# A transformer kernel whose second FFN weights are made ternary at the end of the mix

### Which function is being tuned?

```python
def ternary0(w):                       # first FFN, hidden 640
    m = max(mean(abs(w)), 1e-5)
    return m * where(w > 0.7*m, 1, where(w < -0.7*m, -1, 0))

def ternary1(w):                       # second FFN, hidden 1024
    return clip(round(w / max(mean(abs(w)), 1e-8)), -1, 1)

ffn0 = lambda x: square(relu(x @ ternary0(w_fc).T)) @ ternary0(w_proj).T
ffn1 = lambda x: gelu(x @ ternary1(w1).T + b1) @ ternary1(w2).T + b2
x = x + 0.5 * ffn0(layernorm(x))
x = x + attention0(layernorm(x))       # 16 heads
x = x + 0.5 * ffn0(layernorm(x))
x = x + 0.5 * ffn1(layernorm(x))
x = x + attention1(layernorm(x))       # 32 heads, 8 of K and V, causal
x = x + 0.5 * ffn1(layernorm(x))
```

### What does the change do?

The second FFN's two matrices are no longer loaded at the start but when the last half of the mix has read its part of QA, into that memory; they are summed (ScalarE and VectorE one each) and made ternary in the last half. The high parts of the projection weights are split inside the first FFN (the first matrix) and ahead of the projection's loop (the others), the low parts in the first FFN's last group and after the projection's groups. The projection's groups are normalised one further ahead, and its loops are unrolled. At the start GpSimd runs the first reciprocal root ahead of most semaphore credits and clearing, and ScalarE takes one of the first FFN's two sums. Core of the diff:

```diff
+def ahead(g):
+    return 1 if g == 0 else 0
 # SyncE
-            for n, (w, dst, _) in enumerate(quant):
-                load(w, dst, (ffn_w_in if n < 2 else ffn1_w_in))
+            for w, dst, _ in quant[:2]:
+                load(w, dst, ffn_w_in)
...
+            sp.wait_ge(s["a_full"], phases[2]["a_full"] + 8 * (MIXES - 1) + 2)
+            for w, dst, _ in quant[2:]:
+                load(w, dst, ffn1_w_in)
 # TensorE, projection
-                        if t == 1 and not last:
+                        if t == ahead(g) and not last:
                             transposes(k, g + 1)
 # TensorE, mix, after score(w, par, 3)
+                    if not ahead:
+                        pe.wait_ge(sums_1_ready, 2)
+                        pe.matmul(B[:, 0:2], ones[:, :], sums[:, 2:4], start=True, stop=True).then_inc(tot_ready, 1)
 # ScalarE, first FFN and projection
+                    for g in range(GROUPS - 1):
+                        group(g, False)
+                        if g == 1:
+                            weights_high(0)
...
-                        if t == 2 and not last:
+                        if t == ahead(g) and not last:
                             split_high(k, g + 1, 1 - par)
...
+                for n in range(1, 4):
+                    weights_high(n)
 # ScalarE, mix, last half but one
+                    elif ahead:
+                        act.wait_ge(ffn1_w_in, 16 * 2)
+                        nc.scalar.activation(KA[:, 0:4096].bitcast(F32), landing[id(fc1)], ACT.Abs,
+                                             accum_out=sums[:, 2:3]).then_inc(sums_1_ready, 1)
 # ScalarE, start
-            act.wait_ge(ffn1_w_in, 16 * 2)
-            for n, (_, src, _) in enumerate(quant[2:]):
-                act.wait_ge(sums_1_ready, n)
-                nc.scalar.activation(work[:, 3072:5120], src, ACT.Abs, accum_out=sums[:, n + 2:n + 3]).then_inc(sums_1_ready, 1)
-            act.wait_ge(w_in, 16 * 6)
-            for n, (_, src, dst) in enumerate(split):
-                ...
+            apart_row(0)
+            act.wait_ge(ffn_w_in, 16 * 2)
+            nc.scalar.activation(AH[:, 0:2560].bitcast(F32), landing[id(down0)], ACT.Abs,
+                                 accum_out=sums[:, 1:2]).then_inc(sums_ready, 1)
+            split_high(phases[0], 0)
+            apart_row(1)
 # VectorE, projection
-                        if t == 0 and left:
-                            normalise(k, g + 1)
-                        if t == 2 and left:
+                        if t == ahead(g) and g + 1 < GROUPS:
+                            if g == 0:
+                                statistics(k, 2)
                             split_low(k, g + 1, 1 - par)
-                        if t == 2 and left > 1:
-                            statistics(k, g + 2)
+                        if t == ahead(g) and g + 2 < GROUPS:
+                            normalise(k, g + 2)
+                        if g == 0 and t == 0:
+                            normalise(k, 1)
+                        if t == 2 and g + 3 < GROUPS:
+                            statistics(k, g + 3)
+                    if g + 1 < GROUPS:
+                        weights_low(g + 1)
...
-                    if k is phases[1]:
-                        weights(g)
 # VectorE, mix, last half
                     maxima(2, 3)
+                    if not ahead:
+                        second_sums()
+                        ternary_first(2)
                     divide(w, 0)
                     maxima(4)
                     low(w, 0)
+                    if not ahead:
+                        ternary_second(2)
...
                     low(w, 1)
+                    if not ahead:
+                        ternary_first(3)
+                        ternary_second(3)
 # VectorE, first FFN
                 for g in range(GROUPS):
                     ffn_group(k, g, GROUPS - 1 - g)
-                weights_low(0)
+                    if g == 2:
+                        weights_low(0)
 # GpSimd
+                        if k is phases[0] and g == 0:
+                            zero(KT, k_zeroed)
...
+            credit(first[:4])
 # constants
+            credit(first[4:])
+            rsqrt(phases[0], 0)
+            credit(name for name in s if name not in first)
+            pool.sem_inc(credited, 1)
```

More of the change, by code:

```diff
@@ L331, in macaron_kernel @@
         aparts_zeroed, aparts_in, sums_1_ready = (sem(k) for k in ("aparts_zeroed", "aparts_in", "sums_1_ready"))
-        low_done = sem("low_done")
+        low_done, credited = sem("low_done"), sem("credited")
         setup_step, high_done, pad_zeroed, pad_ready, v_pad, k_zeroed, out_done = (sem(k) for k in (
@@ L349, in macaron_kernel @@
         landing = {id(fc0): VS[:, 0:1280], id(down0): VS[:, 1280:2560], id(qkv0): VS[:, 2560:4096],
-                   id(fc1): AH[:, :].bitcast(F32), id(down1): AL[:, :].bitcast(F32), id(wo0): QT1[:, :].bitcast(F32)[:, DC * D:],
+                   id(fc1): QA[:, 8192:12288].bitcast(F32), id(down1): QA[:, 12288:16384].bitcast(F32), id(wo0): QT1[:, :].bitcast(F32)[:, DC * D:],
                    id(qkv1): QT2[0][:, :].bitcast(F32)[:, 0:DC * ATTS[1].cols],
@@ L513, in ffn @@
                 if k is phases[0]:
-                    pe.wait_ge(sums_1_ready, 2)
-                    pe.matmul(A[:, 0:2], ones[:, :], sums[:, 2:4], start=True, stop=True).then_inc(tot_ready, 1)
                     pe.wait_ge(up_down_ready, 2)
@@ L539, in group @@
                         mm.then_inc(s["qkv_ready"], 1)
-                        if t == 1 and not last:
+                        if t == ahead(g) and not last:
                             transposes(k, g + 1)
[L543 to L550, removed]
+                for g in range(GROUPS):
+                    group(g, g % 2, g == GROUPS - 1)
             def qk(k):
@@ L953, in _ @@
             transposes(phases[0], 0)
-            pe.wait_ge(sums_ready, 1)
+            pe.wait_ge(sums_ready, 2)
             pe.matmul(C[:, 0:2], ones[:, :], sums[:, 0:2], start=True, stop=True).then_inc(tot_ready, 1)
             pe.wait_ge(up_down_ready, 1)
+            pe.wait_ge(credited, 1)
             for k in phases:
@@ L1001, in ffn @@
                     split_high(k, 0)
-                with act.Fori(0, GROUPS - 1) as g:
-                    group(g, False)
+                if k is phases[0]:
+                    for g in range(GROUPS - 1):
+                        group(g, False)
+                        if g == 1:
+                            weights_high(0)
+                else:
+                    with act.Fori(0, GROUPS - 1) as g:
+                        group(g, False)
                 group(GROUPS - 1, True)
@@ L1021, in group @@
                                              scale=1 / WSCALE).then_inc(s["hi_ready"], 1)
-                        if t == 2 and not last:
+                        if t == ahead(g) and not last:
                             split_high(k, g + 1, 1 - par)
-                if not k.primed:
-                    split_high(k, 0)
+                for n in range(1, 4):
+                    weights_high(n)
                 act.wait_ge(pad_ready, 3)
[L1028 to L1033, removed]
+                for g in range(GROUPS):
+                    group(g, g % 2, g == GROUPS - 1)
             def qk(k):
@@ L1190, in proj, with weights_high @@
                 split_high(k.next, 0)
[L1192 to L1202, removed]
-            act.wait_ge(ffn1_w_in, 16 * 2)
-            for n, (_, src, _) in enumerate(quant[2:]):
-                act.wait_ge(sums_1_ready, n)
-                nc.scalar.activation(work[:, 3072:5120], src, ACT.Abs, accum_out=sums[:, n + 2:n + 3]).then_inc(sums_1_ready, 1)
-            act.wait_ge(w_in, 16 * 6)
-            for n, (_, src, dst) in enumerate(split):
+            def weights_high(n):
+                _, src, dst = split[n]
+                act.wait_ge(w_in, 16 * 6)
                 for high, _, part in widened(n, src, dst):
@@ L1211, in _, with apart_row @@
                 op.then_inc(high_done, 1)
+            def apart_row(n):
+                a, t = ATTS[0], (QA, KA)[n]
+                if n == 0:
+                    act.wait_ge(aparts_in, 16)
+                nc.scalar.activation(view(t, 3 * a.hd, (a.row, NT * a.heads), (1, 2 * NEAR)),
+                                     view(aparts, 2 * n * NEAR, (0, NT * a.heads), (1, 2 * NEAR)),
+                                     ACT.Copy).then_inc(pad_ready, 1)
+            apart_row(0)
[4 more added lines that the diff above has]
+            apart_row(1)
+            act.wait_ge(credited, 1)
             for k in phases:
@@ L1301, in low, with group @@
                         in1=view(dst, at, (row, heads), (1, a.hd)), op0=ALU.mult, op1=ALU.subtract)
-                def group(g, par, left):
+                def group(g, par):
                     for t in range(GT):
@@ L1314, in group @@
                         op.then_inc(s["qkv_free"], 1)
```

(71 more changed lines are left out.)

### What did one profiled run look like?

One profiled execution on the slowest core, in us unless ns is written; L12 is line 12 of the kernel. 1 busy time (PEld: TensorE's weight loads), 2 busy tenths in 40 slices (PEclk: granted clock), 3 DMA queues, 4 the chain that ended last, 5 costly groups with the idle time before them and its releaser, 6 DMA issues.

```text
span 1031.2 us, 24545 instructions
## 1 busy us (share of the span) xinstructions
PE 849.5 (82%) x9844; PEld 501.3 (49%) x9844; DVE 726.5 (70%) x1140; ACT 638.2 (62%) x1210; POOL 119.0 (12%) x203
## 2 busy tenths in 40 slices
PE   2785667899887889876699999999989989887997
PEld 1453345676655555543234444444444444436554
DVE  5577666666644777766968888888888888404674
ACT  6882234555552886643157787788887788751665
POOL 3012360000000422200000000000000000001220
PEclk9899888999998999998559999999999999966999
DMA  8000000000000000002000000000000000000011
GB/s 286 0 1 1 0 1 1 2 0 0 0 2 1 3 1 0 1 1 57 6 2 18 18 18 18 18 18 19 21 19 18 23 8 2 2 1 1 1 41 41
DMA packets 16009, 17.28 MB, mean 17 GB/s; under 512 B 5360, under 2 KB 12016, under 8 KB 15920
## 3 DMA queue, kind: packets, MB, share of 16 engines
q1 hardware_dynamic: 15920, 16.01, 5.4%
HBM read 7.35 MB, written 2.10 MB: 9 GB/s over the span
## 4 chain that ended last, share of the span: by engine, by line
PE 54%; DVE 25%; ACT 11%; issue 5%; SPq 1%; POOL 1%; DMA 1%; DVEq 0%; ACTq 0%; POOLq 0%
PE C L671 13%; DVE NMP L1370 8%; PE C L655 7%; PE B L488 6%; PE C L474 4%; ACT work L1079 4%; PE A L724 3%; PE C L606 3%; DVE work L1266 3%; DVE bn L1221 3%; DVE X L1255 2%; ACT KT L1079 2%; PE C L776 2%; PE C L796 2%; PE A L458 2%
## 5 line engine op out<-in xcount | busy, mean ns | idle before, releaser
L1079 ACT ACTIVATE work<-C 128x512 f32<-128x512 f32 (+1 forms) x428 | 209.6, 561 | 90.9 <-PE C L655 90.8
L1370 DVE TENSOR_REDUCE NMP<-B 128x2 f32<-128x1024 f32 (+4 forms) x160 | 177.9, 1112 | 29.1 <-PE B L637 29.1
L1370 DVE TENSOR_REDUCE NMP<-A 128x2 f32<-128x1024 f32 (+4 forms) x160 | 177.8, 1111 | 19.9 <-PE A L637 19.3
L655 PE MATMUL C<-KA 32*128 32x128 f16 (+3 forms) x1152 | 168.4, 284 | 20.2 <-ACT work L1079 12.4
L655 PEld LDWEIGHTS C<-KA 32*128 32x128 f16 x1152 | 71.8, 95 | 137.9 <-ACT work L1079 84.8
L1079 ACT ACTIVATE KT<-C 128x512 f32<-128x512 f32 (+1 forms) x212 | 105.4, 559 | 32.8 <-PE C L655 32.7
L671 PE MATMUL C<-work,VG 128*32 128x128 f32 (+3 forms) x1536 | 113.7, 411 | 7.9 <-ACT OT L1066 6.3
L474 PE MATMUL C<-work,up_w 128*128 128x512 f16 x416 | 110.6, 388 | 5.4 <-DVE up_w L1619 3.9
L488 PE MATMUL B<-down_w,work 128*128 128x256 f16 x640 | 85.0, 277 | 33.1 <-DVE work L1266 32.4
L488 PEld LDWEIGHTS B<-down_w,work 128*128 128x128 f16 x640 | 60.5, 99 | 65.8 <-DVE work L1266 43.1
L1266 DVE TENSOR_TENSOR work<-work 128x512 f16<-128x512 f32 x80 | 63.2, 806 | 40.2 <-ACT work L993 40.1
(11 more groups left out here) (210 smaller groups left out, 1489.5 us busy)
## 6 DMA issues: line engine op xcount, KB each, us to landing
KA<-QA SPq DMA_DIRECT2D x48, 64.0 KB
KA<-QA SPq DMA_DIRECT2D x96, 32.0 KB
X<-x SPq DMA_DIRECT2D x4, 512.0 KB, 9.3
out<-X SPq DMA_DIRECT2D x4, 512.0 KB, 2.9
AH<-fc SPq DMA_DIRECT2D x1, 1024.0 KB, 8.6
AL<-down SPq DMA_DIRECT2D x1, 1024.0 KB, 10.6
KA<-NMT SPq DMA_DIRECT2D x64, 2.0 KB
VS<-qkv SPq DMA_DIRECT2D x1, 768.0 KB, 8.7
```

The source lines that it names most:

```text
L655: mm = pe.matmul(C[:, o:o + w], keys_of(h, b, kt * P, P), queries_of(h, b, qh * BANK + q, w), start=(n == 0 and SETS[x] not in DIAGONAL), ...
L1079: nc.scalar.activation(PR1[n % 3][:, h * BANK:h * BANK + w], C[:, st % 3 * BANK:st % 3 * BANK + w], ACT.Exp, scale=float(HD1) ** -0.5).the ...
L1370: nc.vector.tensor_reduce(dst, src, AX_X, ALU.max, negate=True).then_inc(s["slot_free"], 1)
```

### What were the times without the change?

| what | value |
|---|---|
| median of 3 runs (lowest to highest) | 1033.72 us (1032.48 to 1035.42) |
| profiled execution, its time / its span | 1032.9 us / 1031.2 us |
| busy over the span: TensorE, VectorE, ScalarE, GpSimd | 82%, 70%, 62%, 12% |
| granted TensorE clock, mean over the span | 0.923 |
| 0 to 28.7 us (setup): TensorE, VectorE, ScalarE busy | 7.5, 14.9, 18.7 us |
| 28.7 to 78 us (first FFN) | 40.5, 33.6, 40.5 us |
| 78 to 141 us (first projection) | 40.5, 43.7, 18.8 us |
| 295 to 312 us (last half of the mix) | 11.6, 4.8, 7.5 us |

### Faster or slower?

Run time went down by 2.6%.

The changed kernel took 1006.31 us (median of 4 runs, 1003.46 to 1007.82) against 1033.11 us of the kernel before in the same comparison (4 runs, 1032.48 to 1035.42). The ratio is 0.9735, with a 95% interval of 0.9712 to 0.9758: faster by 26.8 us. The profiled execution took 1003.46 us with a span of 1001.7 us; it is the fastest of the four, and the other three, at 1006.0 to 1007.8, show a mean granted clock of 0.921 to 0.926 where it shows 0.929.

The account below looks back on a forecast made before the run. ScalarE was to pace the start; the projection took 63 us because groups wait for normalisation, transposes and splits in turn. Gains 9.5 - 2.5 + 3.5 + 13 - 1 = 22.5 us give 1011 us, 1004 to 1019 in 8 of 10 cases.

Parts of the forecast that it names:

- The start, without ScalarE's sums and splits: Start, where ScalarE sets the pace: with sums and splits gone, first Relu near 19 us instead of 28.75, 9.5 us gained.
- The earlier first normalisation: Start: the first normalisation runs before GpSimd's other setup, put at some 1.5 us.
- The first FFN, with two weight splits put into it: First FFN: two inserted weight operations, on ScalarE and VectorE, lose 2.5 us.
- The 1.5 us of the split on ScalarE: First FFN: inserted weight operation of 1.5 us on ScalarE, mostly in its slack.
- The 1.7 us of the one on VectorE: First FFN: inserted weight operation of 1.7 us on VectorE, straight on the chain.
- The first matmul of the projection earlier by 3.5 us: End of first FFN: without the VectorE split there, the projection starts about 3.5 us earlier.
- The projection itself, without the ternary pairs and with groups prepared one further ahead: First projection: about 42 us from first to last tile instead of 56; 13 us gained, not all sure.
- The end of the mix, with the moved ternary work: End of mix: about 10 us of VectorE work falls into idle gaps of 5.0, 2.3 and 5.5 us; 1 us lost.
- The way to be slower that was named: Mix's end: late load or its TensorE sum stalls some 15 us, projection gains nothing: about 1038 us; slower 0.03.

### Why was the prediction right, and where its sum was not?

The forecast was 1011 us (1004 to 1019); 1006.3 was measured. The main cause of the outcome is the first projection, whose stretch from the FFN's last add to the mix fell by 19.5 us, because its groups are prepared one further ahead, the ternary pairs are gone from between them and its first matmul no longer waits for a split; next to it comes the start, 10.3 us. With the start's loads, sums and splits put back alone, the first Relu came at 28.6 us instead of 18.3 and the kernel took 1018.9 us; with the old order of preparing the projection's groups, two pairs of operations of the ternary pairs' shape and the first low split's old place put back together, the stretch came to 63.1 us (44.7 changed, 64.2 before) and the kernel to 1022.3 us.

- **The start, without ScalarE's sums and splits: 9.5 us forecast, 10.3 to 10.4 measured.** The reason given was right: the sums, a wait for the last small load and four splits stood between finished matmuls and the first Relu. The earlier first normalisation, put at 1.5 us, came 2.0 us earlier (7.74 instead of 9.73), and the first hidden matmuls 2.3 us earlier (16.40 instead of 18.74). In the changed kernel the Relu waits for these matmuls, so this seems to be part of the 10.4 us; it was not run alone.
- **The first FFN, with two weight splits put into it: a loss of 2.5 us forecast, 0.5 us gained (46.67 us from VectorE's first low part of hidden values to its last add, 47.18 before).** This is the term that failed, in two steps. The 1.5 us of the split on ScalarE were called mostly hidden and were wholly so: the group after that split took 11.66 us, as before. The 1.7 us of the one on VectorE did lie on the chain: the last group went from 11.03 to 12.69. But the forecast had no term for TensorE's clock. Before, TensorE stood still from 23.7 to 31.5 us, waiting for that Relu, and did the next 5.5 us of matmuls at a granted clock of 0.53; the first group took 12.83 us from low part to add, and takes 10.67 now, at 1.00. That is 2.2 us that the shorter start gave back later. With the sums and splits put back at the start, the clock was 0.59 after a pause of 7.1 us and the group took 12.14, which is 1.5 of the 2.2 us.

Two rows by stretch of the kernel before show it: stretch, its span, busy time and count of TensorE, its weight loads, VectorE, ScalarE and GpSimd, granted clock (0.5 is the level of 1.2 GHz, 1.0 that of 2.4 GHz), DMA share and GB/s.

```profile
23.70:31.53 7.83, 0.00 (x1) 0.00 (x1) 0.69 (x1) 7.71 (x15) 0.67 (x1) 0.67 0.00 0
31.53:37.00 5.47, 5.47 (x22) 3.21 (x23) 2.88 (x6) 4.43 (x8) 0.00 (x0) 0.53 0.00 0
```

And of the kernel after, the same work:

```profile
21.20:31.20 10.00, 9.46 (x66) 6.29 (x67) 7.08 (x19) 8.89 (x16) 6.32 (x8) 1.00 0.00 1
```

The Trainium skill (TensorE: Matmul & The Clock Gate, section "Why this matters for your kernels") says that a long enough idle gap between bursts of matmuls brings the engine back to its lower clock; this trace agrees, with 0.53 after the gap of 7.8 us.

- **The first matmul of the projection earlier by 3.5 us, as the low split no longer holds it back: measured 3.5** (1.6 us ahead of the last add's end instead of 1.9 behind it). Putting this split alone back behind the FFN cost the stretch 4.5 us and gave the FFN 1.7 back, 2.8 us in all by the profiles; the medians of the kernels lie 1.9 us apart, with runs that overlap.
- **The projection itself, without the ternary pairs and with groups prepared one further ahead: 13 us forecast.** From first to last tile on VectorE it takes 40.5 us (42 forecast) instead of 55.3, and from the first matmul to the mix 16.0 us less. The mechanism was right and the term too small by 3 us: its own figures said 14 from tile to tile, 13 were counted and 14.8 measured, and another 1.2 us lie between the first matmul and the first tile. Here too the forecast had nothing for TensorE's clock: before, a tile's twelve matmuls took 3.66, 3.48 and 3.23 us behind the pauses of 3.4 to 4.3 us that the first split and VectorE's work between the groups made, and 1.97 at the full clock. In the whole stretch TensorE was busy for 40.55 us with matmuls that take 36.99 now. The two causes had been named and not sized apart. Put back into the changed kernel, the old order of preparing the groups alone costs the stretch 7.9 us, all of it waiting, as no engine is busier; two pairs of the ternary pairs' shape alone cost it 9.6 us, 7.25 of VectorE work and 2.4 of TensorE at a lower clock after the pauses that they make; together they cost 15.5.

The chain of waits of the kernel before has the matmuls of such tiles (start us, us, what; that of 3.66 us begins at 81.27), and its row by stretch has the busy time and the clock, from the FFN's last add to the mix:

```profile
90.02 1.97 PE C L536 x12
...
105.37 3.48 PE C L536 x12
...
122.95 3.23 PE C L536 x12
```

```profile
77.96:142.17 64.21, 40.55 (x217) 22.47 (x218) 44.01 (x106) 19.19 (x55) 22.73 (x39) 0.92 0.00 1
```

- **The end of the mix, with the moved ternary work: a loss of 1 us forecast, none measured.** From the mix's first transposes to the out phase's first add it took 174.37 us before and 174.32 after. The 9.5 us of VectorE work (2.27 + 1.28 + 2.34 + 1.28 + 2.35) fit the three gaps of 5.0, 2.3 and 5.5 us in which VectorE had waited for TensorE. The way to be slower that was named, a late load or a late sum, did not come about: VectorE waited 0.48 us for the sum, inside the first gap.
- **From there to the end** the profiled execution lost 0.9 us in code that is the same, which is no part of the change, and the other runs were 2.6 to 4.4 us longer than the profiled one. Why they were longer is open; all that is known of them is a lower mean clock, 0.921 to 0.926 instead of 0.929. The terms as measured add up to 10.3 + 0.5 + 3.5 + 16.0 + 0.05 = 30.4 us by the out phase, against 22.5 forecast; the medians are 26.8 us apart. So the measured time lies nearer to the forecast than its terms do, and that is luck: the sum was 7.9 us short, and 3.6 of them were lost again behind the out phase and in the longer runs, for which it had no term.

### What carries over to other kernels?

Work that only has to be done some time is cheap where its engine is shown idle ahead of a wait for another engine, and dear between the groups of a stage in which every engine takes its turn (here nothing at the mix's end, and 9.6 us for two pairs in the projection); read both from the idle time in the timeline, gap by gap, before moving it. Preparing a group one further ahead can win as much as taking work away, without making any engine less busy: compare the stretch with its fullest engine. When a move closes or opens a pause of TensorE, count the matmuls after the pause as well, at the clock that the profile grants there.

### What did the runs show of the hardware?

The same pause does not always lower the clock. The low split moved into the FFN leaves TensorE idle for 3.00 us in its last group. In the changed kernel's profile the eight matmuls after it took 1.03 us at the full clock, and with ScalarE's sums and splits put back at the start 1.86 us; that group's clock was 1.00 in one and 0.88 in the other.

The timeline of TensorE, kernel after:

```profile
58.29 1.03 PE L496 MATMUL B<-down_w,work 128*128 128x256 f16 x8 [3.00 <-DVE work L1280]
```

With the sums and splits put back at the start:

```profile
69.84 1.86 PE L500 MATMUL B<-down_w,work 128*128 128x256 f16 x8 [3.00 <-DVE work L1289]
```

The group took 12.69 us in two profiles (the changed kernel, and with the old order of preparing the projection's groups) and 14.0 to 14.4 in three (with the start's work put back, with two pairs of VectorE operations added in the projection, and with these pairs and the old order); without the split in it, 11.0. In the two with the pairs the eight matmuls behind the pause still took 1.03 us, and the next eight of their form 1.91 and 1.92: the clock can also fall after the pause is over. The mix's first transposes follow a second pause of 3.00 us in all eight profiles: sixteen of them took 1.05 us in four and 1.36 to 1.87 in the other four. So a pause of that length, in the FFN's last group, is a risk of some 1.5 us that one profile does not show, and it may be part of why the runs of these kernels spread more; that was not tested.
